# Attention handed between ScalarE and TensorE by chunks of two column blocks instead of single blocks

**Profile.** One profiled execution on the slowest core, in us unless ns is written; L12 is line 12 of the kernel. 1 busy time (PEld: TensorE's weight loads), 2 busy tenths in 40 slices (PEclk: granted clock), 3 DMA queues, 4 the chain that ended last, 5 costly groups with the idle time before them and its releaser, 6 DMA issues.

```text
span 4263.0 us, 37482 instructions
## 1 busy us (share of the span) xinstructions
PE 2489.4 (58%) x8674; PEld 1546.6 (36%) x8782; DVE 2593.1 (61%) x6725; ACT 1557.4 (37%) x1745; POOL 3057.5 (72%) x3204
## 2 busy tenths in 40 slices
PE   1322335666556666555666655666655556666789
PEld 0111123443333443333343333344433334443456
DVE  5554556666576666666666657666666665666642
ACT  3112233344333334343334434333434333443344
POOL 4777777777777777777777777777777777777710
PEclk6655667877777887777777777787777778777889
DMA  7455556676766677776767676667677676766520
GB/s 287 149 188 174 188 185 202 214 223 205 232 222 212 198 232 212 216 231 204 221 210 223 204 232 222 214 198 231 207 220 232 205 221 205 214 202 197 175 83 35
DMA packets 477222, 865.97 MB, mean 203 GB/s; under 512 B 308298, under 2 KB 309204, under 8 KB 456660
## 3 DMA queue, kind: packets, MB, share of 16 engines
q0 software_dynamic: 153600, 419.64, 34.2%
q1 hardware_dynamic: 56308, 321.91, 20.2%
q10 hardware_dynamic: 267264, 123.85, 10.5%
HBM read 690.98 MB, written 119.54 MB: 190 GB/s over the span
## 4 chain that ended last, share of the span: by engine, by line
POOL 34%; issue 16%; PE 15%; ACTq 12%; ACT 10%; DMA 6%; DVE 5%; POOLq 0%; DVEq 0%; SPq 0%
POOL near L468 34%; ACTq L555 12%; PE acc L1290 6%; DMA nm_c<-nm_q 5%; ACT nm_t L513 4%; ACT wgt L549 2%; PE acc L1246 2%; ACT pen L543 2%; PE bank L1240 1%; DVE highest L874 1%; PE bank L1203 1%; DVE stat L735 1%; PE pen L1282 1%; PE acc L1232 1%; ACT wgt L524 1%
## 5 line engine op out<-in xcount | busy, mean ns | idle before, releaser
L468 POOL DMA_INDIRECT near<-table_dram,idx x3200 | 3057.3, 955 | 1012.2 <-issue 974.2
L1290 PE MATMUL acc<-hid,wgt 128*128 (+1 forms) x4096 | 1111.2, 420 | 351.2 <-ACT wgt L549 332.8
L1290 PEld LDWEIGHTS acc<-hid,wgt 128*128 128x128 f32 x4096 | 835.4, 210 | 507.7 <-issue 350.0
L874 DVE TENSOR_TENSOR highest<-near,highest 128x512 f32<-128x512 f32 x1280 | 889.7, 695 | 43.8
L1223 PE MATMUL bank<-w_sb,h_t 128*128 128x256 f32 x1024 | 381.7, 537 | 405.8 <-ACT h_t L647 405.8
L513 ACT ACTIVATE nm_t<-adj_i,big_c 128x2048 bf16<-128x2048 int32 x128 | 497.1, 3934 | 129.7 <-issue 124.9
L647 ACT ACTIVATE h_t<-bank 128x512 f32<-128x512 f32 x128 | 76.4, 597 | 1089.6 <-PE bank L1217 840.1
L549 ACT ACTIVATE wgt<-pen,a_slope 128x512 f32<-128x512 f32 x448 | 303.6, 678 | 460.3 <-issue 245.7
L1223 PEld LDWEIGHTS bank<-w_sb,h_t 128*128 128x128 f32 x1024 | 264.9, 272 | 491.2 <-ACT h_t L647 442.3
L898 DVE CUSTOM_DVE_ANT_0 lin<-acc,nm_q 128x2048 bf16<-128x2048 f32 x108 | 247.5, 2291 | 235.6 <-ACT acc L668 232.8
L543 ACT ACTIVATE pen<-a_b,a_rise 128x512 f32<-128x512 f32 x448 | 307.5, 690 | 162.0 <-DMA nm_c<-nm_q 146.3
(11 more groups left out here) (148 smaller groups left out, 2248.1 us busy)
## 6 DMA issues: line engine op xcount, KB each, us to landing
adj_i<-in_adj_dram SPq DMA_DIRECT2D x128, 1024.0 KB
nmask_dram<-nm_t ACTq DMA_DIRECT2D x128, 512.0 KB
nm_q<-nmask_dram SPq DMA_DIRECT2D x29, 2048.0 KB, 8.5
near<-table_dram,idx POOLq DMA_INDIRECT x3200
h_q<-table_dram SPq DMA_DIRECT2D x32, 512.0 KB, 4.3
x_q<-in_x_dram SPq DMA_DIRECT2D x32, 512.0 KB, 5.2
xmid_dram<-x_q SPq DMA_DIRECT2D x32, 512.0 KB, 4.3
o_q<-xmid_dram SPq DMA_DIRECT2D x32, 512.0 KB, 6.7
```

The source lines that it names most:

```text
L468: pool.indirect_dma_start(out=near[:, t % 2, k, :], out_offset=None, in_=table, in_offset=bass.IndirectOffsetOnAxis(ap=idx[:, t, k:k + 1], ...
L874: nc.vector.tensor_tensor(highest[:, :], pair(k), highest[:, :], ALU.max).then_inc(mx_step, 1)
L1290: mm = nc.tensor.matmul(acc[:, t, 0:C + 1], wgt_part(j)[:, t * P:(t + 1) * P], hid[:, bass.ds(batch * NJ + j, 1), 0:C + 1].rearrange("p a ...
```

**Timings so far.**

| what | value |
|---|---|
| median of 3 runs | 4264.57 us (4260.17 to 4265.5) |
| profiled execution | 4264.78 us, span 4263.0 us |
| GpSimd (POOL) busy | 3057.5 us, 72% |
| VectorE (DVE) busy | 2593.1 us, 61% |
| TensorE (PE) busy | 2489.4 us, 58% |
| ScalarE (ACT) busy | 1557.4 us, 37% |
| DMA | 865.97 MB, mean 203 GB/s |
| TensorE clock granted | 0.753 of full speed on average |

**Task.**

```python
h = relu(layernorm(x))                                  # layer 0
idx = first 25 neighbours of each node
agg = h[idx].max(over the 25)
x = x + relu(concat([h, agg]) @ W0 + b0)
h = relu(layernorm(x))                                  # layer 1
hidden = h @ W.T
attn = leaky_relu(a1[:, None] + a2[None, :], 0.2)       # 2048 x 2048 scores a graph
attn = where(adj > 0, attn, attn - 1e12)
x = x + softmax(attn) @ hidden + bias
```

**Change tried.** Attention is handed over by chunks in steps 4 to 30. On ScalarE the order in a chunk was Exp, Relu, Exp, Relu; it is now Exp, Exp, Relu, Relu, with one wait for both blocks ahead of each pair. On TensorE the order was products of one block, penalty of the block two ahead, twice; it is now both penalties of the next chunk, then both products of this one. The transposes of masks stay behind the second Relu. `last_quad` is not changed.

```diff
-            def rising_part(a, j):
-                c = j // 2
+            def rising_chunk(a, c):
                 act.wait_ge(nm_c_in[c % 2], 16 * T * (NJ // 4 * a + c // 2 + 1))
-                leaky(NJ * a + j, j, a1_b[:, :], a2_rise)
+                act.wait_ge(wgt_made, NJ * a + 2 * c + 2)
+                for j in (2 * c, 2 * c + 1):
+                    nc.scalar.activation(pen[:, j % 2, :], a1_b[:, :], ACT.Relu, bias=a2_rise[:, j:j + 1], scale=RISE
+                                         ).then_inc(lin_made, 1)
 
             def chunk(a, c):
+                h = NJ * a + 2 * c
+                act.wait_ge(wgt_used, h + 2)
+                act.wait_ge(pen_made, h + 2)
                 for j in (2 * c, 2 * c + 1):
-                    weights(NJ * a + j, j, a2_slope)
-                    if j + 2 < NJ:
-                        rising_part(a, j + 2)
+                    nc.scalar.activation(wgt_part(j), pen[:, j % 2, :], ACT.Exp, bias=a2_slope[:, j:j + 1]
+                                         ).then_inc(wgt_made, 1)
+                if c + 1 < NJ // 2:
+                    rising_chunk(a, c + 1)
                 if c + 2 < NJ // 2:
                     turned_masks(c + 2)
...
                     act.wait_ge(b1_free, b1.n + 1)
-                    for j in range(2):
-                        rising_part(a, j)
+                    rising_chunk(a, 0)
...
-            def penalty_turned(a, j):
-
-                i = j % 2
-                pe.wait_ge(lin_made, NJ * a + j + 1)
+            def penalty_turned(a, c):
+
+                pe.wait_ge(lin_made, NJ * a + 2 * c + 2)
+                for i in range(2):
+                    part_turned(c, i)
+
+            def part_turned(c, i):
                 nc.tensor.matmul(pen[:, i, :], ones_b[:, :], m_r[:, :], start=False, stop=False, skip_group_check=True)
-                nc.tensor.matmul(pen[:, i, :], neg_ident[:, :], nm_c[:, j // 2 % 2, i, :], start=False, stop=True,
+                nc.tensor.matmul(pen[:, i, :], neg_ident[:, :], nm_c[:, c % 2, i, :], start=False, stop=True,
                                  skip_group_check=True).then_inc(pen_made, 1)
...
             def chunk(a, c):
+                if c + 1 < NJ // 2:
+                    penalty_turned(a, c + 1)
+                pe.wait_ge(wgt_made, NJ * a + 2 * c + 4)
+                if c == 0:
+                    pe.wait_ge(out_made, a + 1)
                 for j in (2 * c, 2 * c + 1):
-                    pe.wait_ge(wgt_made, NJ * a + j + 3)
-                    if j == 0:
-                        pe.wait_ge(out_made, a + 1)
                     products(a, j, j == 0, j == NJ - 1)
-                    if j + 2 < NJ:
-                        penalty_turned(a, j + 2)
```

More of the change, by code:

```diff
@@ L1299, in attend_setup @@
                 pe.wait_ge(b1_free, b1.n + 1)
-                for j in range(2):
-                    penalty_turned(a, j)
+                penalty_turned(a, 0)
             def chunk(a, c):
+                if c + 1 < NJ // 2:
[3 more added lines that the diff above has]
+                    pe.wait_ge(out_made, a + 1)
                 for j in (2 * c, 2 * c + 1):
-                    pe.wait_ge(wgt_made, NJ * a + j + 3)
-                    if j == 0:
-                        pe.wait_ge(out_made, a + 1)
                     products(a, j, j == 0, j == NJ - 1)
-                    if j + 2 < NJ:
-                        penalty_turned(a, j + 2)
             def last_quad():
```

**Forecast.** The gathers on GpSimd were taken to pace the kernel: 38 us before the first, 4,031 us of gathers and 194 us behind the last sum to 4,263 us, as before. The forecast was 4263 us, range 4254 to 4272.

**After the run.** The kernel needs nearly the same time, 0.35% more.

| | before | after |
|---|---|---|
| median of runs | 4260.27 us (12 runs, 4256.76 to 4265.5) | 4272.98 us (11 runs, 4267.42 to 4292.92) |
| ratio after / before | | 1.0035, 95% interval 1.0023 to 1.0047 |
| profiled execution | 4264.78 us, span 4263.0 us | 4276.13 us, span 4274.3 us |
| last gather starts at | 4069.0 us | 4082.6 us |
| span behind it | 194.0 us | 191.7 us |

The kernel became slower by about 0.35%, by a little more than the range that I gave (4254 to 4272 us). The whole difference of the two spans lies ahead of the last gather: it starts 13.6 us later, and what follows it takes 2.3 us less.

A forecast was written before the change was run, and what follows sets the result against it.

The forecast's parts named there:

- attention runs beside the gathers and does not slow them: Steps with and without attention: each stretch holds 101 gathers in 126 us, so attention was taken not to delay GpSimd.
- The net is one or two microseconds a step either way: Attention loop: gain on ScalarE against later products on TensorE, one or two us a step, faster or slower.
- The gain of 5 us on ScalarE: ScalarE in attention: both Exp run while masks are on their way, about 0.7 us a chunk, 5 us over 8 chunks.
- Products start some 3 us later, most of which shows at the end of a step: TensorE: a chunk's products start after both Exp, both Relu and four penalty matmuls, some 3 us later.
- The rival that I priced: Held products lengthen 27 attended steps by 1.5 us, 12 us slack runs out, gathers wait: about 4292 us; slower given 0.11.
- What can move is the 32 us by which the gathers exceed their bare pitch: GpSimd's gathers: 4,031 us observed against about 3,999 us bare; this excess may move a few us with other transfers' timing.

**Why the prediction was wrong.**

I forecast no change, on the ground that the gathers on GpSimd pace the kernel, never wait for VectorE, and leave attention to run beside them. The kernel took 4272.98 us instead of 4260.27, ratio 1.0035 (1.0023 to 1.0047).

**The main cause.** On TensorE the change holds the products of a chunk back until both penalties of the next chunk are done, and those wait for two Relu on ScalarE. At the end of a step 32 product matmuls instead of 16 are then left in one block, behind a stand of 1.7 to 2.6 us, and in 22 of 27 steps TensorE's granted clock falls to half in or just ahead of that block. That makes attention's chain longer by 0.9 us a step (126.9 instead of 126.0 us from step to step, on the mean of steps 5 to 26). VectorE cannot close a quad, and so cannot start the next maxima, before the last product. Call lag the time from a step's first gather to the copy of its row maxima on ScalarE, with which its attention starts: it grows from 77 to 93 us, and when these 16 us of slack are gone the gathers wait for a free half of their buffer, from 1986.68 us on, 15.6 us in sum in eight places. The last gather starts 13.6 us later, and what follows it takes 2.3 us less than before. With TensorE's old order put back and ScalarE's new one kept, the kernel took 4262.81 us (ratio 1.0000, 0.9991 to 1.0009) and the gathers had no such wait; with TensorE's new order alone it took 4448.02 us and they waited 179.1 us.

**How much of it is the clock.** The closing block took 8.39 us on the mean instead of the 7.10 us that it takes at full clock: 1.3 us a step, more than the 0.9 us by which the step grew. The loss goes into the step: where the block began 73.0 to 73.3 us behind the row maxima, the step was 126.9 us with 7.10 us (steps 15 and 23) and 129.1 to 129.2 us with 8.8 us (steps 8 and 14). By these numbers I estimate that with full clock there the products would have ended at 78.6 us behind the row maxima instead of 79.9 (79.1 before the change), so the clock can account for the whole growth of the step. No run kept the clock up in this order, and the clock is lower elsewhere in a step before the change too (0.753 of full speed on average, 0.748 after), so the share is an estimate and not shown; that the new order on TensorE brings the fall in the closing block is shown, since with the old order the closing block had full clock in all 27 steps, before the change and with ScalarE's new order alone.

**The step that failed: "attention runs beside the gathers and does not slow them" was right before the change, and the wrong thing to rest on.** I took it from two stretches, with and without attention, that both hold 101 gathers in 126 us, and from the gathers' idle time. Both say that gathers did not wait; neither says how far attention was from making them wait. A step of attention's loop was as long as 100 gathers: 126.0 against 125.7 us, with the lag growing from 76.9 us in step 15 to 80.9 us in step 25. The two were balanced. The chain of waits of the kernel before had it in print: POOL held 34% of the whole, yet between 1500 and 3400 us the chain ran over mask transposes, ScalarE, TensorE and VectorE without one gather (after the change between 700 and 3900 us, and POOL's share is 13%). The Trainium skill, "Perfetto Trace Analysis", section Identifying the Most-Contended Engine, takes the busy share as a fair measure of how close GpSimd is to its limit; here that share was 72%, and the engine had no time left, since 974.2 us of gaps of 0.3 us belong to its gathers. The measurement decides. The same page, section Optimization Strategy, says that a gap that repeats on the engine that should be saturated can mean too few buffers; the trace agrees, in that the waits of 1.5 to 3.2 us stand where a gather needs the half of the buffer whose maximum is not made.

The share of each line in that chain, in the stretch from 2000 to 2100 us of the kernel before:

```profile
by line: ACTq L555 19.3%; PE acc L1290 13.5%; issue 11.4%; DMA nm_c<-nm_q 9.1%; ACT wgt L549 6.9%; ACT pen L543 4.3%; ACT nm_t L513 4.0%; PE bank L1240 3.8%; PE bank L1203 3.4%; PE pen L1282 2.7%; DVE stat L735 2.6%; PE pen L1283 2.0%; PE a
```

**"The net is one or two microseconds a step either way": the size was near, what I made of it was not.** The products end 0.8 us later in a step, and the step was 1.5 us longer up to the first wait and 0.9 us on the mean of all. In this sentence lay the answer; I then put it at nothing in the sum, as a gain was not to be had and a loss seemed covered by slack. But a loss that comes in each of 27 steps adds up, and the slack is there only once: 27 x 0.9 = 24 us, of the 16 us of slack the kernel before already used 5 (its lag grew from 77.2 to 82.6 us), and 24 - 11 = 13 us, the size of what was measured. That the size of the net was near was in part luck: the forecast had no clock in it.

**The gain of 5 us on ScalarE: mostly there, and given back.** The last Exp starts 3.4 us earlier in a step (72.4 instead of 75.8 us behind the row maxima). But from its start the products take 7.5 instead of 3.4 us: 3.5 us more because 32 matmuls in place of 16 are left, 1.3 us because of the clock, less 0.6 us because the block begins further ahead of the last Exp. The gain is not one of ScalarE's order by itself. With ScalarE's new order and TensorE's old one the last Exp came only 0.9 us earlier, and why is open: its waits for penalties and for products came to 339.7 and 19.2 us there and to 59.9 and 298.8 us in the whole change, the same sum; what fell was idle time to which the profile gives no cause, from 110.6 to 8.5 us. So the gain and the loss come with the same order on TensorE, and the loss is the larger by 0.8 us.

**"Products start some 3 us later, most of which shows at the end of a step": the size was near, the place half right.** It shows in two places. With chunk 6 alone in the old order on TensorE the time was 4266.10 us (ratio 1.0015, with runs from 4259.93 to 4281.53 us), with chunk 1 alone 4266.16 us (ratio 1.0010), both with steps of 126.5 us. Chunk 1 matters because layer 0's transposes of the third tile stand behind it in TensorE's order; its copy on ScalarE came at 35.7 instead of 34.4 us, and at 34.5 us with that chunk put back.

**The rival that I priced came true in kind.** It had products held behind the penalties, 1.5 us more a step, 12 us of slack and 4292 us; measured were 0.9 us, 16 us and 4273 us. To give a slower kernel only 11% was the fault, with two loops this close. The price of a longer loop was then measured by itself on the kernel before: 1.5 us more in each step cost 5.5 us in all, 3.0 us cost 31.9 us. So a microsecond a step costs about 4 us over the first 1.5 us, and about 26 / 1.5 = 18 us beyond them, over the 27 steps. (The sum above is rough: for the step of 128.2 us that 3.0 us gave it says 27 x 2.2 - 11 = 48 us. The profiled execution, from which the step is read, took 42.6 us more than that of the kernel before, the median of its runs 31.9 us.)

**"What can move is the 32 us by which the gathers exceed their bare pitch": a sum on the wrong figure.** It took the median of a gather, 0.946 us. The mean is 0.955 us, before and after the change, and 3199 x (0.955 + 0.305) = 4,031 us is all of the observed stretch. So nothing was left over there to move, and what moved were new waits.

**What stays open.** What decides in which steps the clock falls was not found, and how the kernel would do in this order without it was not run. The order itself costs as well: with TensorE's new order alone the products ended 7.8 us later in a step, of which the clock in the closing block has 1.8 us. The old order for both chunks 1 and 6 together was not run either.

**What to carry to other kernels.**

An engine that never waits shows that it sets the pace, not that the loop beside it has room: measure the lag of that loop behind the pacing engine at several steps, and see whether it stays, shrinks or grows. Slack in a ring of buffers is a stock, used once, while a longer step is paid in each step; compare the number of steps times the loss with the stock. When a producer and a consumer hand over in larger groups, look at what is left behind the last group, and at what work of others stands behind a held-back group in the same engine's order; and read the end of many steps, since a single one can be an exception (here the clock kept its full speed in 5 of 27).

**What the runs showed of the hardware that was not expected.**

TensorE's granted clock fell inside or just ahead of the closing products in 22 of 27 steps of the changed kernel. Windows of its trace: length, PE busy (count), granted clock as a share of full speed, DMA share, GB/s; the first is the step told in detail above, the other two lie in the step in which the gathers then waited 3.17 us:

```profile
2088.80:2095.90 7.10, 7.08 (x33) 1.00 0.91 360
...
2214.60:2219.00 4.40, 4.40 (x12) 0.50 0.97 411
2219.00:2224.10 5.10, 5.09 (x22) 0.94 0.56 175
```

```profile
2212.58 0.45 PE L1290 MATMUL pen<-m_r,ones_b 3*128 3x512 bf16 x1 [2.35 <-ACT pen L562]
...
2214.44 9.65 PE L1298 MATMUL acc<-hid,wgt 128*128 x32
...
1450.55 0.38 PE L1290 MATMUL pen<-m_r,ones_b 3*128 3x512 bf16 x1 [1.69 <-ACT pen L562]
...
1451.85 8.66 PE L1298 MATMUL acc<-hid,wgt 128*128 x32
```

A share of 0.50 is the lower of its two levels, 1.2 of 2.4 GHz. In the second case TensorE had stood 2.35 us for the Relu, in the first 1.70 us and kept its clock. But the length of the stand does not decide it alone: in step 10 TensorE stood 1.69 us, and the block took 8.66 us. Where the block of 16 had no such stand just ahead of it (before the change), it kept full clock in all 27 steps. Moving work so that TensorE waits first and then has a block of matmuls can cost this too: 9.65 us instead of 7.10.
